# Half of the clearing of the second layer's node sums, issued one stage earlier

### What is the reference?

```python
def _layer(x, node_idx, edge_idx, norm_n2e, norm_e2n, W_n2e, W_e2n):
    h = x @ W_n2e
    msg = norm_n2e[:, None] * h[node_idx]
    e = jax.ops.segment_sum(msg, edge_idx, num_segments=NUM_EDGES)
    e = jax.nn.relu(e)
    h2 = e @ W_e2n
    msg2 = norm_e2n[:, None] * h2[edge_idx]
    n = jax.ops.segment_sum(msg2, node_idx, num_segments=NUM_NODES)
    return (n, e)
...
x1, _ = _layer(x, node_idx, edge_idx, norm_n2e, norm_e2n, W0_n2e, W0_e2n)
x1 = jax.nn.relu(x1)
x2, _ = _layer(x1, node_idx, edge_idx, norm_n2e, norm_e2n, W1_n2e, W1_e2n)
```

### Which lines change?

The phase gets an argument `ahead`: a table, its semaphore and a number of clears. With it SyncE issues those clears in the down part, spread over the 49 loads of sums, each directly before the load. For e0 it names half (50) of the clears of NS1; the up part of e1 issues the other 50. Nothing else is altered.

```diff
@@ hyper_layer_phase, SyncE, loads of the down part
                 for n in range(TR):
                     if n >= RR:
                         sp.wait_ge(s_t, 2 * (n - RR + 1) + 1)
+                    if ahead:
+                        rows_of, sem, upto = ahead
+                        for k in range(upto * n // TR, upto * (n + 1) // TR):
+                            clear_rows(sp, rows_of, S["zero"], k, sem)
                     t = TR - 1 - n
                     sp.dma_start(z[n % RR][:], sumv[:, J * t:J * (t + 1), :]).then_inc(s_z[n % RR], 16)
@@ gnn_kernel
                                       up=(T["NS0"], S["cleared0"], EARLY, CLEARS), early=early,
-                                      scatter=(T["META"], V["midx"], V["meta"]), listing=(V, T["LIST"]))
+                                      scatter=(T["META"], V["midx"], V["meta"]), listing=(V, T["LIST"]),
+                                      ahead=(T["NS1"], S["cleared1"], CLEARS // 2))
                 hyper_layer_phase(nc, S, "e1", T["NS0"], SW, T["SUMS"], S["w_n2e1"], S["w_e2n1"], T["NS1"], S["cleared1"],
-                                  up=(T["NS1"], S["cleared1"], 0, CLEARS), homes=(S, V, T), gather=T["HOME"])
+                                  up=(T["NS1"], S["cleared1"], CLEARS // 2, CLEARS), homes=(S, V, T), gather=T["HOME"])
```

More of the change, by code:

```diff
@@ L664, in store, with hyper_layer_phase @@
                      self.T["HOME"].rearrange("(n p j) o -> p n (j o)", p=P, j=J)).then_inc(self.s_ho, 16)
-def hyper_layer_phase(nc, S, tag, table, tw, sums, w1, w2, nodes, clear, up, scatter=None, listing=None, homes=None, gather=None, early=None):
+def hyper_layer_phase(nc, S, tag, table, tw, sums, w1, w2, nodes, clear, up, scatter=None, listing=None, homes=None, gather=None, early=None, ahead=None):
     RR = 3
```

### What did one profiled run look like?

One profiled execution on the slowest core, in us unless ns is written; L12 is line 12 of the kernel. 1 busy time (PEld: TensorE's weight loads), 2 busy tenths in 40 slices (PEclk: granted clock), 3 DMA queues, 4 the chain that ended last, 5 costly groups with the idle time before them and its releaser, 6 DMA issues. The chain is left out here.

```text
span 6923.1 us, 79085 instructions
## 1 busy us (share of the span) xinstructions
PE 4231.5 (61%) x18793; PEld 3135.4 (45%) x18793; DVE 4853.9 (70%) x15962; ACT 3300.3 (48%) x7376; POOL 3964.7 (57%) x3167
## 2 busy tenths in 40 slices
PE   3568882058885888499766657988885677600000
PEld 1257772047774666378522113547774566500000
DVE  6635554634545778599599996866665999587676
ACT  0023330023332555388455555758884788633333
POOL 4757776757774878666255526611113565277766
PEclk9789996579997999699866668989998899855555
DMA  8744546955445999699688878989996677476665
GB/s 305 287 100 77 79 73 181 352 147 79 75 76 124 348 348 348 198 337 336 197 280 287 295 259 313 378 287 328 331 337 223 229 254 244 177 262 232 234 229 196
DMA packets 646112, 1634.06 MB, mean 236 GB/s; under 512 B 128454, under 2 KB 283878, under 8 KB 630290
## 3 DMA queue, kind: packets, MB, share of 16 engines
q1 hardware_dynamic: 459954, 1234.83, 51.6%
q0 software_dynamic: 185696, 394.18, 21.2%
HBM read 816.50 MB, written 813.62 MB: 235 GB/s over the span
## 5 line engine op out<-in xcount | busy, mean ns | idle before, releaser
L805 POOL DMA_INDIRECT NS<-e_tot,e_idx x392 | 648.8, 1655 | 296.3 <-ACT e_tot L1063 223.4
L2285 ACT ACTIVATE l_z<-l_a,l_nb,l_rs 128x256 f32<-128x256 f32 x1176 | 608.4, 597 | 367.5 <-DMA out_dram<-l_z,k_ids 215.8
L1674 POOL DMA_INDIRECT l_eg<-HBT,k_nsrc x392 | 475.7, 1213 | 395.8 <-DVEq L1899 153.9
L939 DVE TENSOR_SCALAR e_eq<-e_pk,z_skey 128x128 f32<-128x128 f32 x588 | 203.7, 347 | 635.4 <-DMA NS<-e_tot,e_idx 607.7
L2164 POOL DMA_INDIRECT out_dram<-l_z,k_ids x392 | 425.1, 1084 | 170.0 <-issue 115.1
L2323 ACT ACTIVATE l_a<-l_a,l_eshare 128x64 f32<-128x64 f32 (+1 forms) x1372 | 379.7, 366 | 254.0 <-DVE l_eshare L1936 194.3
L1717 PE MATMUL l_pb<-l_jx,k_ones 128*128 128x128 f32 x26 | 5.2, 351 | 804.9 <-DVE l_jx L1954 804.9
L2207 PE MATMUL l_pm<-k_w_L3b,l_zt 128*128 128x258 f32 x1568 | 405.2, 417 | 130.3 <-ACT l_o L2255 130.3
L1063 ACT ACTIVATE e_tot<-e_pa 128x520 f32<-128x520 f32 x196 | 118.3, 603 | 762.1 <-DMA NS<-e_tot,e_idx 751.0
L1206 POOL DMA_INDIRECT XH<-n_o,z_home x392 | 396.9, 1013 | 120.8 <-issue 113.1
L2464 DVE BATCH_NORM_STATS2 l_bs<-l_a 128x6 f32<-128x256 f32 x1176 | 451.6, 407 | 20.4 <-DMA l_a<-X 10.1
(11 more groups left out here) (398 smaller groups left out, 13789.1 us busy)
## 6 DMA issues: line engine op xcount, KB each, us to landing
NS<-z_zero SPq DMA_DIRECT2D x200, 520.0 KB
HBT<-l_o SPq DMA_DIRECT2D x196, 528.0 KB
l_a<-HBT SPq DMA_DIRECT2D x196, 528.0 KB, 5.8
GSUMS<-l_erun SPq DMA_DIRECT2D x72, 1056.0 KB
l_a<-XH SPq DMA_DIRECT2D x98, 528.0 KB
HA<-n_o SPq DMA_DIRECT2D x98, 528.0 KB
l_a<-HA SPq DMA_DIRECT2D x98, 528.0 KB
n_r<-NS SPq DMA_DIRECT2D x98, 520.0 KB
```

What stands on the lines that cost most here:

```text
L805: pool.indirect_dma_start(out=nodes, out_offset=bass.IndirectOffsetOnAxis(ap=idx[q % DEEP][:, k:k + 1], axis=0), in_=tot[q % 2][:, k, :], ...
L1674: pool.indirect_dma_start(out=self.g[b % self.ng][:, k, :], out_offset=None, in_=self.table, in_offset=bass.IndirectOffsetOnAxis(ap=self.i ...
L2285: last = act.activation(z[:, j, 0:D], a[:, j, 0:D], ACT.Identity, bias=self.nb[b][:, col:col + 1], scale=self.rs[b][:, col:col + 1])
```

### What were the times without the change?

| what | us |
|---|---|
| median of three runs | 6918.2 (6907.63 to 6920.47) |
| profiled execution | 6924.79, its span 6923.1 |
| up part of e1, first gather issued to last gather ended | 1126.86 to 1405.86 |
| down part of e0, a stretch of it | 480 to 1000 |
| all clears (NS<-z_zero) | 200 issues, 520.0 KB each |

### What was predicted before the run?

The prediction took the second layer's up part as DMA-bound for long stretches, the first layer's down part as a scatter chain. Gain 28 us (18 + 10) less cost 15 us: net 13, 6918 to 6905 us, range 6878 to 6934.

### Faster or slower?

About level: a run takes 0.49% more time than it did.

The changed kernel takes 6950.88 us (median of 12 runs, 6925.05 to 6974.44) against 6919.44 us before (13 runs, 6905.08 to 6929.71): the ratio is 1.0049, with a 95% interval of 1.0035 to 1.0063. It is slower by 31 us, where 6905 us, and a gain, had been forecast; the forecast range ended at 6934 us.

The account below looks back on a forecast made before the run.

Parts of the forecast that it names:

- Step one of the prediction: Second hyperedge layer's up part: DMA-bound for long stretches, so 50 fewer clears gain 28 us (18 gathers, 10 final wait).
- the floor of 259 us: Up part: GpSimd's own pace, 196 gathers and 3 of the list at 1.00 + 0.30 us, limits the gain.
- the 24.71 us wait behind the last gather: End of the up part: stores stand in the backlog of clears; 10 us of the wait were to go.
- Step two of the prediction: First layer's down part: each of 50 clears before a load costs 0.3 us, 15 us in all.
- the surcharge of a load: First layer's down part: tick with a 512 KB load 6.99 us, without 6.81; 0.18 us, 9 us for 50 clears.
- the danger: Down part: clear and load still occupy DMA at the second scatter, 50 us cost, 6940 us; slower by over 0.2%: 0.22.

### Why the change made the kernel slower, and where the prediction failed

**The main cause.** Each of the 50 clears (520 KB) was issued directly before a load of sums (512 KB) in the first layer's down part, whose ticks are a chain: in each tick, a step of about 7 us, two indirect scatters must land before the next tick's may be issued. The pair together delays that landing. The load ticks went from 7.08 to 7.75 us, all other ticks stayed at 6.8, and the part from 748.9 to 778.3 us. Those 29 us stand against 31 that the kernel lost (6919.44 to 6950.88 us); the other stages differ by -2, -2 and +8 us, which is within their scatter. With the same 50 clears issued one tick away from the loads the part took 753.1 us and the kernel 6911.27 us, against 6914.84 us for the kernel before beside it (ratio 0.9999, 0.9982 to 1.0016). With the 50 clears added in the down part and none taken away elsewhere the kernel took 6950.31 us, the changed kernel's time.

**Step one of the prediction, that the second layer's up part is bound by DMA for long stretches and gives back 28 us: wrong.** The DMA share of 1.03 at 409 GB/s in 1260 to 1300 us was real, but nothing was to be gained by lowering it. The stage took 303.7 us with 100 clears, 301.6 with 50, and 301.4 with none at all (its clears put in a stage of their own), where the DMA share was 0.56 and the rate 175 GB/s. The prediction had the floor of 259 us for GpSimd's 199 issues at 1.00 + 0.30 us, and then ascribed 18 of the 20 us above it (279) to the clears. With no clear the gathers still took 275.4 us. It also took the 24.71 us wait behind the last gather for a backlog of clears; with half of the clears it was 19.61 us and with none 25.98 us. What fills the time instead is VectorE: in two stretches of the stage its tiles of running sums take 8 to 17 us each, while GpSimd gathers on until its ring of eight tiles is full. With 100 clears the second such stretch ended 242 us into the stage, and the last eight tiles followed at 3.8 to 5.6 us, with the DMA engines at about 410 GB/s still; with 50 it ended 268 us in and with none 281 us in, and the last tiles followed at 3.0 us. VectorE's last four additions began 298, 296 and 296 us into the stage. So the clears did slow single tiles, but what the lighter traffic gave per tile, the later slow stretch took. These slow tiles read as follows (VectorE and GpSimd on the timeline of the kernel before):

```profile
1209.98 0.48 DVE L868 SCALAR_TENSOR_TENSOR e_run<-e_run,k_same,e_g 128x256 f32<-128x256 f32 x1 [1.26 <-DVE e_run L868]
1211.38 0.18 DVE L849 RECIPROCAL e_inv<-e_inv 128x4 f32<-128x4 f32 x1 [0.91 <-remote]
1212.78 0.48 DVE L868 SCALAR_TENSOR_TENSOR e_run<-e_run,k_same,e_g 128x256 f32<-128x256 f32 x1 [1.22 <-remote]
```

```profile
1209.43 0.99 POOL L775 DMA_INDIRECT e_g<-NS,z_src  x1 [0.30 <-issue]
1210.72 1.00 POOL L775 DMA_INDIRECT e_g<-NS,z_src  x1 [0.30 <-issue]
```

VectorE starts an instruction every 1.4 us where it has 0.2 to 0.5 us of work, at about the pace of the gathers' issues. With 100 clears both stretches ended as GpSimd paused (4.33 us ahead of 1232.5 and 4.34 us ahead of 1368.8), its ring being full. Why was not tried, and why a stretch sets in stays open; that it doesn't come from the clears is shown by the kernel without them, which has it too.

The Trainium skill, "GPSIMD Engine Reference", section "1. Specifications", lists GpSimd's SBUF interfaces as shared with VectorE, with contention for VectorE instructions in a 2-port mode or with two SBUF inputs. The rows above show no longer instruction: an addition takes 0.48 us in the slow tiles as in the fast ones, and the lost time lies between the instructions. Whether contention is behind that no run here shows.

**Step two of the prediction, that the clears cost 0.3 us each in the down part, 15 us: the mechanism right, the size half.** They cost 29.4 us, 0.6 us each. The prediction read the surcharge of a load from two ticks as 0.18 us; over all ticks it is 0.25 (7.08 against 6.83 us). It also named the danger, that the pair still occupies the engines when the tick's second scatter is due, and by it gave 1 us a clear, a gain of 28 us and 6940 us in all. That this time is the nearest one is luck: the cost was set too high and the gain doesn't exist. What the prediction missed is that the price hangs on the moment of the issue. Eight pairs issued 1.3 to 1.7 us into the tick had ticks of 9.22 us, 2.18 above a load alone (7.04 us, the one late load left out); the other 34 had 7.40 us, 0.36 above. That is 8 x 2.18 = 17 us and 34 x 0.36 = 12 us. Four of the 34 were issued 0.5 to 1.2 us ahead of the tick and cost nothing (6.84 us). With nearly all pairs issued 1.8 us or more into the tick the load ticks took 9.20 us and the kernel 6999.14 us (ratio 1.0122). A single load issued as late, with no clear, had ticks of 7.36 us, and the kernel's 7 us are within the noise (ratio 1.0012, 0.9995 to 1.0030). So neither the bytes nor the late start is dear by itself. In a tick with no plain transfer the DMA engines stand still for the first 2.2 us, until the first scatter's rows come; a transfer of half a megabyte fits into that gap, a megabyte doesn't unless it starts ahead of the tick, and one that starts 2.3 us in moves the end of the transfers from 5.7 to 8.0 us.

**What makes a pair late.** A pair is released when TensorE has turned the block before. Behind a tick of 7.8 us or more TensorE's granted clock was in half of the cases 0.74 to 0.76 over the next tick instead of 1.00 (a stretch at 1.2 GHz instead of 2.4). TensorE then needed 7.0 us to its turns instead of 5.3, and they came 1.1 us into the following tick, where for a punctual pair they came 0.6 us ahead of it. In the trace of the changed kernel from 700 us on all six pairs behind such a slower tick were late, and in that of the kernel with the 50 clears added all 15. So the reading is: punctual pairs make some ticks of 7.8 to 8.7 us, some of these are followed by a lower clock, this makes the next pair late, and that tick takes 9.3 us. It would also explain the wider spread of the changed kernel's times, 49 us from the lowest to the highest where the kernel before had 25: the number of late pairs differs from run to run (8 in one profile of 6956.61 us, 15 in the kernel with the clears added, in a profile of 6969.52 us). This link is read from the traces; that lateness costs is shown by a run, that the clock makes it is not.

The Trainium skill, "DMA: Bandwidth & Descriptors", section "Queues, rings and completion order", says that each DMA engine takes turns between the queues that have work, packet by packet. The trace fits it, but doesn't show the turns themselves: in a late tick the plain queue's 1.06 MB and the indirect queue's 0.27 MB, started together, were done at about 8.0 us of the tick, and in an early one, where part of the plain transfer ran before the scatters, at 5.9 us.

### What carries over to other kernels?

A DMA share near 1 says that the engines are full, not that anyone waits: look first whether the engine that issues goes on at its own pace through that stretch (here 1.00 + 0.30 us a gather), and which engine ends the stage (here VectorE); if neither waits long for a transfer, expect little from fewer bytes. When filler transfers are put under a chain of small dependent DMAs, the average rate (0.50 of the engines in use here) says nothing of their price either; look for the gap in which the engines stand still in each link (here the first 2.2 us of a tick), and give each one a slot of its own there, away from the transfers that are there already. Here this made the difference between 31 us lost and none.

### What did the runs show of the hardware that was not expected?

- A clear of 520 KB in a tick of its own cost nothing (6.79 us on the mean against 6.83 with no transfer), also where it went out at the tick's start (6.73 us, 7 ticks). A load of 512 KB at the tick's start cost 0.25 to 0.3 us, but little when it went out 0.1 to 1.3 us ahead of it (6.85 us, 8 ticks of the kernel before).
- The same megabyte on the plain queue cost nothing when issued 0.5 to 1.2 us ahead of a tick (6.84 us, 4 ticks) and 2.4 us when issued 1.3 to 1.7 us into it (9.22 us, 8 ticks).
- Halving the DMA rate of the up part (349 to 175 GB/s) left GpSimd's pace of descriptor writing as it was: 210.6 us for the 199 indirect DMAs of the stage with 100 clears, 211.8 with none.
